# Two residual additions of a graph network move from GpSimd to VectorE

### What does this kernel compute?

```
xc = transpose(h)                                   # features x nodes
c  = relu(bn1(conv1d(xc, conv1_w, 0)))
c  = bn2(conv1d(c, conv2_w, 8))                     # 17 taps along the nodes
x_conv = transpose(relu(c + xc))                    # c + xc: the residual
...                                                 # x_nmp: messages weighted by exp(-dist)
gi = concat(x_conv, x_nmp) @ w_ih.T + b_ih;  gh = xc.T @ w_hh.T + b_hh
r, z = sigmoid(gi_r + gh_r), sigmoid(gi_z + gh_z)
out = (1 - z) * tanh(gi_n + r * gh_n) + z * h
```

### What does the change do?

GpSimd loses `he` and `ho`. VectorE gets both, `he` between the four `cc` operations and the copy `dlt`, `ho` between `nm0` and the statistics of `x3`; the two waits for them in front of `hq` and `cv` go. The loop of VectorE, ScalarE and TensorE is also cut at another place: the order of each engine's instructions is otherwise the same, but VectorE's pass now begins with `hq` (it began with the statistics of `x2`), ScalarE's with `ht_hi` (`xn_hi`), TensorE's with the transposes of `xh3` (the fourth tap of Q).

```diff
@@ GpSimd
-                if on[1]:
-                    pool.wait_ge(S["pea_done"], k + 1)
-                    nc.gpsimd.tensor_tensor(he[:], parity(ht[:, p], 0), pe_sb[:, 0], ALU.add).then_inc(S["he_done"], 1)
...
-                if on[1]:
-                    pool.wait_ge(S["peb_done"], k + 1)
-                    nc.gpsimd.tensor_tensor(ho[:], parity(ht[:, p], 1), pe_sb[:, 1], ALU.add).then_inc(S["ho_done"], 1)
@@ VectorE
...
                 if on[0]:
+                    dve.wait_ge(S["pea_done"], k)
+                    nc.vector.tensor_tensor(he[:], parity(ht[:, q], 0), pe_sb[:, 0], ALU.add).then_inc(S["he_done"], 1)
                     dve.wait_ge(S["l_psum"], k)
                     nc.vector.tensor_copy(dlt[:], DLT).then_inc(S["dlt_done"], 1)
...
+                if on[0]:
+                    dve.wait_ge(S["peb_done"], k)
+                    nc.vector.tensor_tensor(ho[:], parity(ht[:, q], 1), pe_sb[:, 1], ALU.add).then_inc(S["ho_done"], 1)
                 if on[1]:
                     dve.wait_ge(S["x3_done"], k + 1)
                     bn(x3[:, s], st3, S["st3_done"])
...
-                if on[0]:
-                    dve.wait_ge(S["conv2_done"], k)
-                    dve.wait_ge(S["ho_done"], k)
-                    nc.vector.scalar_tensor_tensor(ho[:], CQ, bns_n[:], ho[:], ALU.mult, ALU.add).then_inc(S["hq_done"], 1)
```

More of the change, by code:

```diff
@@ L432, in body @@
                 p, q = s % 2, (s + 1) % 2
+                if on[1]:
+                    act.wait_ge(S["ht_psum"], k + 1)
+                    nc.scalar.activation(ht_hi[:, p], XA[:], ACT.Relu).then_inc(S["ht_hi_done"], 1)
+                    act.wait_ge(S["ht_psum"], k + 1)
+                    nc.scalar.activation(ht[:, p], XA[:], ACT.Relu).then_inc(S["ht_done"], 1)
                 if on[0]:
@@ L542, in body @@
                     nc.scalar.activation(self1[:], GH[:], ACT.Copy).then_inc(S["self1_done"], 1)
[L543 to L547, removed]
             steps(act, body)
@@ L615, in body @@
                 p, q = s % 2, (s + 1) % 2
+                if on[-1]:
+                    dve.wait_ge(S["conv2_done"], k - 1)
+                    nc.vector.scalar_tensor_tensor(ho[:], CQ, bns_n[:], ho[:], ALU.mult, ALU.add).then_inc(S["hq_done"], 1)
+                if isinstance(k, int) and k == 0:
+                    sum_taps()
+                if on[1]:
+                    dve.wait_ge(S["a1_done"], k + 1)
+                    dve.wait_ge(S["self1_done"], k + 1)
+                    dve.wait_ge(S["ns_done"], k + 1)
+                    for g in range(G):
+                        last = nc.vector.scalar_tensor_tensor(pre[:, g], XC[:, g], ns_out[:, g:g + 1], self1[:, g], ALU.mult, ALU.add)
+                    last.then_inc(S["pre_done"], 1)
@@ new lines, in body @@
+                if on[3]:
+                    dve.wait_ge(S["deg_done"], k + 3)
+                    nc.vector.tensor_scalar(deg0[:], deg[:], 0.0, None, ALU.is_equal).then_inc(S["deg0_done"], 1)
+                    dve.wait_ge(S["deg_done"], k + 3)
+                    nc.vector.tensor_scalar(pind[:, 0:4], deg[:], 1.0, DEG_EPS, ALU.add, ALU.add).then_inc(S["pind_done"], 1)
+                if on[-1]:
+                    dve.wait_ge(S["hq_done"], k - 1)
+                    nc.vector.scalar_tensor_tensor(parity(cv, 1), CR, bns[:, 1:2], ho[:], ALU.mult, ALU.add).then_inc(S["cv_done"], 1)
@@ new lines, in body @@
+                if on[0]:
+                    dve.wait_ge(S["ht_done"], k)
+                    nc.vector.tensor_tensor(ht_lo[:, q], ht[:, q], ht_hi[:, q].bitcast(f32),
+                                            ALU.subtract).then_inc(S["ht_lo_done"], 1)
+                if on[3]:
+                    dve.wait_ge(S["deg0_done"], k + 3)
+                    nc.vector.tensor_tensor(pind[:, 4:8], deg[:], deg0[:], ALU.add).then_inc(S["pind_done"], 1)
+                if on[-1]:
+                    dve.wait_ge(S["conv2_done"], k - 1)
+                    nc.vector.scalar_tensor_tensor(parity(cv, 0), CQ, bns[:, 1:2], he[:], ALU.mult, ALU.add).then_inc(S["cva_done"], 1)
@@ new lines, in body @@
+                if on[3]:
+                    dve.wait_ge(x_loaded[p], (u + 2) * 16)
+                    bn(x_in[:, p], st0, S["st0_done"])
+                if on[-1]:
+                    dve.wait_ge(S["xn_hi_done"], k - 1)
+                    nc.vector.tensor_tensor(xn_lo[:], GI[:], xn_hi[:].bitcast(f32), ALU.subtract).then_inc(S["xn_lo_done"], 1)
+                    dve.wait_ge(S["cva_done"], k - 1)
+                    dve.wait_ge(S["xc_hi_done"], k - 1)
+                    nc.vector.scalar_tensor_tensor(xc_lo[:], cv[:], 0.0, xc_hi[:].bitcast(f32), ALU.max,
+                                                   ALU.subtract).then_inc(S["xc_lo_done"], 1)
@@ new lines, in body @@
+                if on[3]:
+                    dve.wait_ge(S["st0_done"], k + 3)
+                    aggregate(st0, mv0, S["mv0_done"])
+                if on[2]:
+                    if isinstance(k, int):
+                        dve.wait_ge(S["loads_first"], N_FIRST * 16)
+                    dve.wait_ge(S["rsd_done"], k + 2)
+                    nc.vector.tensor_tensor(dm[:], rsd[:, 0:4], mask_cols(k + 1), ALU.mult).then_inc(S["dm_done"], 1)
+                if on[3]:
+                    dve.wait_ge(S["pind_done"], 2 * (k + 3))
+                    nc.vector.tensor_scalar(deg0[:], deg0[:], -1.0, 1.0, ALU.mult, ALU.add).then_inc(S["is0_done"], 1)
+                    dve.wait_ge(S["mv0_done"], k + 3)
+                    nc.vector.tensor_scalar(pin0[:], mv0[:, :, 1], LN_EPS, None, ALU.add).then_inc(S["pin0_done"], 1)
@@ new lines, in body @@
+                if on[-2]:
+                    dve.wait_ge(S["ot_psum"], k - 2)
+                    if not isinstance(k, int) or u + p - 2 > 0:
+                        dve.wait_ge(x_stored[q], (u + p - 2) * 16)
+                    nc.vector.scalar_tensor_tensor(x4[:, q], XB, -1.0, x3[:, (s + 1) % 4], ALU.add, ALU.add).then_inc(S["x4_done"], 1)
+                if on[1]:
+                    dve.wait_ge(S["spl_done"], k + 1)
+                    nc.vector.scalar_tensor_tensor(sp[:], pre[:], 0.0, sp_l[:], ALU.max, ALU.add).then_inc(S["sp_done"], 1)
+                    dve.wait_ge(S["sp_done"], k + 1)
+                    nc.vector.tensor_tensor(x2[:], x1[:], sp[:], ALU.add).then_inc(S["x2_done"], 1)
@@ new lines, in body @@
+                if isinstance(k, int) and k == -1:
+                    constants()
+                if on[2]:
+                    if isinstance(k, int):
+                        dve.wait_ge(S["loads_first"], N_FIRST * 16)
+                    dve.wait_ge(S["w0_done"], k + 2)
+                    for g in range(G):
+                        last = nc.vector.scalar_tensor_tensor(y0[:, g], b0_bc[:], rsd[:, g:g + 1], XA[:, g], ALU.mult, ALU.add)
+                    last.then_inc(S["y0_done"], 1)
@@ L890, in body @@
                 p, q = s % 2, (s + 1) % 2
[L891 to L901, removed]
-                if on[1]:
-                    pe.wait_ge(S["r_lo_done"], k + 1)
-                    nc.tensor.transpose(DRT, flat(dr).bitcast(f32), ident[:]).then_inc(S["r_psum"], 1)
-                if on[3]:
-                    pe.wait_ge(S["z1_done"], k + 3)
-                    pe.wait_ge(S["z1b_done"], k + 3)
-                    transposes(XA, z1).then_inc(S["z1t_psum"], 1)
-                if on[1]:
-                    taps_q(7, 8)
-                    pe.wait_ge(S["cs_lo_done"], k + 1)
-                    pe.wait_ge(S["pea_done"], k + 1)
-                    pe.wait_ge(S["peb_done"], k + 1)
-                    taps_r(0, 2)
[L915 to L919, removed]
-                    pe.wait_ge(S["z1t_done"], k + 3)
-                    per_graph(GH, lambda g: z1t[:, g], lambda g: w1ns[:]).then_inc(S["w1_done"], 1)
-                if on[1]:
-                    pe.wait_ge(S["dlt_done"], k + 1)
-                    pe.wait_ge(S["drt_done"], k + 1)
-                    nc.tensor.matmul(flat(XB), dlt[:], flat(drt), start=True, stop=True).then_inc(S["dist_done"], 1)
-                    taps_r(2, 9).then_inc(S["conv2_done"], 1)
-                if on[3]:
-                    pe.wait_ge(S["y1_done"], k + 3)
-                    per_graph(XC, lambda g: adj_t[:, (s + 2) % 4, g], lambda g: y1[:, g]).then_inc(S["a1_done"], 1)
                 if on[2]:
@@ L1003, in body @@
                     pe.wait_ge(S["peb_done"], k + 2)
-                    taps_q(0, 3)
+                    taps_q(0, 4)
+                if on[3]:
+                    wait(pe, S["dlt_done"], k + 2)
+                    pe.wait_ge(S["h2_done"], k + 3)
+                    per_graph(GR, lambda g: h2[:, g], lambda g: adj_t[:, (s + 2) % 4, g]).then_inc(S["a2_done"], 1)
+                if on[2]:
+                    taps_q(4, 7)
+                if on[3]:
+                    pe.wait_ge(S["z2t_done"], k + 3)
```

(29 more changed lines are left out.)

### What does the profiler show before the change?

One profiled execution on the slowest core, in us unless ns is written; L12 is line 12 of the kernel. 1 busy time (PEld: TensorE's weight loads), 2 busy tenths in 40 slices (PEclk: granted clock), 3 DMA queues, 4 the chain that ended last, 5 costly groups with the idle time before them and its releaser, 6 DMA issues.

```text
span 993.5 us, 20310 instructions
## 1 busy us (share of the span) xinstructions
PE 915.5 (92%) x6496; PEld 838.8 (84%) x6496; DVE 888.5 (89%) x3538; ACT 744.7 (75%) x1698; POOL 327.2 (33%) x302
## 2 busy tenths in 40 slices
PE   2479999999999999999999999999999999999995
PEld 2368998898889988989989888898988999989984
DVE  4688999999999998999999999899989999998854
ACT  1457787788878778887877887787788778778764
POOL 3323343333334432323433332343323244332210
PEclk9869999999999999999999999999999999999998
DMA  5000011110101110010111101011100011100000
GB/s 159 6 17 22 23 33 33 33 33 12 33 23 32 32 32 23 20 32 22 32 32 32 30 13 32 22 32 32 32 14 30 21 32 32 32 12 12 12 12 21
DMA packets 53349, 28.27 MB, mean 28 GB/s; under 512 B 2464, under 2 KB 53024, under 8 KB 53152
## 3 DMA queue, kind: packets, MB, share of 16 engines
q1 hardware_dynamic: 53280, 27.55, 9.4%
HBM read 19.15 MB, written 8.39 MB: 28 GB/s over the span
## 4 chain that ended last, share of the span: by engine, by line
DVE 39%; PE 34%; ACT 21%; issue 4%; SPq 1%; POOL 1%; DMA 0%; DVEq 0%; ACTq 0%
ACT xh L427 9%; DVE cc L670 5%; PE bank_a L849 4%; DVE st L598 4%; PE bank_c L855 3%; ACT drt L525 3%; PE bank_a L855 3%; DVE stc L598 3%; PE bank_rb L980 2%; DVE u L638 2%; ACT z1t L518 2%; DVE t L627 2%; DVE x L647 2%; DVE vn L703 2%; DVE rn L692 2%
## 5 line engine op out<-in xcount | busy, mean ns | idle before, releaser
L862 PE MATMUL bank_conv<-c_hi,w_hi 128*128 128x264 f32 (+1 forms) x544 | 161.2, 296 | 4.4 <-DVE c_lo L621 4.4
L385 POOL TENSOR_TENSOR x2b<-x,b_bc 128x512 f32<-128x512 f32 x32 | 41.2, 1289 | 352.7 <-DVE x L831 352.7
L863 PE MATMUL bank_conv<-c_lo,w_hi 128*128 128x264 f32 (+1 forms) x544 | 156.4, 288 | 0.0
L864 PE MATMUL bank_conv<-c_hi,w_lo 128*128 128x264 f32 (+1 forms) x544 | 156.1, 287 | 0.0
L862 PEld LDWEIGHTS bank_conv<-c_hi,w_hi 128*128 128x128 f32 x544 | 102.9, 189 | 9.6 <-DVE c_lo L621 7.1
L863 PEld LDWEIGHTS bank_conv<-c_lo,w_hi 128*128 128x128 f32 x544 | 102.7, 189 | 2.4
L864 PEld LDWEIGHTS bank_conv<-c_hi,w_lo 128*128 128x128 f32 x544 | 102.5, 188 | 0.0
L598 DVE BATCH_NORM_STATS2 st<-x 128x6 f32<-128x128 f32 x384 | 83.0, 277 | 9.1 <-issue 9.0
L863 PE MATMUL bank_conv<-cs_lo,w_hi 128*128 128x256 f32 x288 | 82.2, 285 | 0.0
L862 PE MATMUL bank_conv<-cs_hi,w_hi 128*128 128x256 f32 x288 | 82.0, 285 | 0.0
L864 PE MATMUL bank_conv<-cs_hi,w_lo 128*128 128x256 f32 x288 | 81.9, 284 | 0.0
(11 more groups left out here) (211 smaller groups left out, 3055.1 us busy)
## 6 DMA issues: line engine op xcount, KB each, us to landing
x_in<-in_x SPq DMA_DIRECT2D x32, 256.0 KB, 2.9
adj_in<-in_adj SPq DMA_DIRECT2D x32, 256.0 KB, 3.2
out<-x SPq DMA_DIRECT2D x32, 256.0 KB, 2.3
w_raw<-in_conv_t SPq DMA_DIRECT2D x1, 1088.0 KB, 6.9
w_raw<-in_ih_t SPq DMA_DIRECT2D x1, 384.0 KB, 6.7
w_raw<-in_hh_t SPq DMA_DIRECT2D x1, 192.0 KB, 6.4
b_bc<-in_rows SPq DMA_DIRECT2D x2, 64.0 KB, 2.9
w<-in_w_t SPq DMA_DIRECT2D x1, 64.0 KB, 2.9
```

The lines of the kernel that those rows point to most:

```text
L385: nc.gpsimd.tensor_tensor(x2b[:], x2[:], b2_bc[:].unsqueeze(1).broadcast_to([P, G, P]), ALU.add).then_inc(S["x2b_done"], 1)
L862: nc.tensor.matmul(dst, w_hi[:, w], hi, start=start, stop=False)
L863: nc.tensor.matmul(dst, w_hi[:, w], lo, start=False, stop=False)
L864: return nc.tensor.matmul(dst, w_lo[:, w], hi, start=False, stop=stop)
```

### How long did it take before?

| what | value |
|---|---|
| time, median of 3 (lowest, highest) | 995.28 us (994.2, 995.3) |
| the profiled execution: time, its span | 995.4 us, 993.5 us |
| busy: TensorE, VectorE, ScalarE, GpSimd | 915.5 (92%), 888.5 (89%), 744.7 (75%), 327.2 (33%) us |
| chain that ended last: VectorE, TensorE, ScalarE, GpSimd | 39%, 34%, 21%, 1% |
| `he` on GpSimd, 32 of them | 24.4 us busy, idle before it 114.9 us, for `pe_sb` |
| `ho` on GpSimd, 32 of them | 24.3 us busy, no idle before it |
| VectorE idle before the statistics of line 598, no release recorded | 9.0 us, 5 times |

### Faster or slower?

Change in run time: +0.68%.

The changed kernel takes 1001.5 us (median of four, 1000.72 to 1003.36) where the kernel before, run beside it, takes 995.29: a ratio of 1.0068, interval 1.005 to 1.0085. It is slower by about 6.2 us. The profiled execution took 1002.0 us, with a span of 1000.2. Lines of the page after: the span, busy time by engine, the instruction queue of the DMA engines, the chain that ended last.

A forecast was written before the change was run, and what follows sets the result against it. VectorE was taken to set the pace together with TensorE. Time given back against the added operations made 0 to -2.5 us over 32 steps, with the loop cut neutral: 992.8 us predicted, range 984 to 1002.

The forecast's parts named there:

- GpSimd's `he` and `ho` hold up VectorE: VectorE's `cc` and `nm` beside GpSimd's `he` and `ho`: moving these gives back at least 0.35 and 0.25 us a step.
- each addition costs 0.40 us on VectorE: Two 256-column operations added to VectorE: estimated 0.40 us each, from 0.45 us for 288 columns; 0.35 net of overlap.
- the sum of the two is 0 to -2.5 us: Over 32 steps: `he` against time returned gives about nothing to -0.08 us each; the wait before `m3` absorbs `ho`.
- `cc` might be slow for another reason: VectorE's `cc`: slow for a reason other than `he`, nothing returned there, 0.40 us a step on the path, 1008 us.
- the one on the loop cut: VectorE's new loop end: equally dense stretch beside a TensorE wait, counted neutral, some us either way; old pauses cost 9.0 us.

### Why was the prediction wrong?

The measured outcome has one main cause: VectorE's loop was cut at another place, and its loop ends (five branches back to the loop's start) became dearer: the steps that hold them take 19.6 us more than ordinary steps, instead of 8.2, so 11.4 us more. With the new cuts alone and the additions left on GpSimd the kernel took 1004.43 us, 9.4 above the kernel before; with the additions alone and the old cuts it took 991.46, 3.6 below. With VectorE's cut alone moved, and those of ScalarE and TensorE left where they were, it took 1001.52, all of the changed kernel's time.

Point by point, as the prediction had it:

- That GpSimd's `he` and `ho` hold up VectorE, and that their end gives back at least 0.35 us at `cc` and 0.25 at `nm`, was right within a few hundredths. `cc` fell from 455 to 344 ns each (four of them: 0.44 us), `nm` from 370 to 153 (0.22 us). The longest `cc` took 843 ns before and 349 after.
- That each addition costs 0.40 us on VectorE was right: 420 and 419 ns.
- That the sum of the two is 0 to -2.5 us was right in sign and too small: an ordinary step became 0.18 us shorter, where at most 0.08 was forecast, and the additions alone made the kernel 3.6 us faster (991.46 us, where the prediction had 992.8 for the whole). What gives the other 0.1 us a step was not followed up.
- That `cc` might be slow for another reason, the way in which the kernel would end near 1008 us, did not happen. The kernel was slower for a reason outside that rival.
- The step that failed is the one on the loop cut: "the new one lies in an equally dense stretch, though beside a wait of TensorE. I count it as neutral". The prediction had called the cut its uncertain part, "with some us either way", but put it into the sum at nothing; it measured 9.4 us by itself. How dense the stretch is says little. Three things decide what a loop end costs, and the new cut was worse in each.
  - How much VectorE work is queued when the branch is reached. The time from the branch to the first instruction is about 3 us in either kernel, but four `y` of 1.11 us covered part of it before and one `ot` of 0.69 after, so the pauses in front of the pass rose from 9.0 to 12.3 us in all.
  - Who waits behind it. After the change TensorE needs `pre`, one of the first results of a pass, and stood still for it up to 2.8 us a pass, 15.8 us in all instead of 2.8. At three of five loop ends its granted clock then fell to about half for some 4 us.
  - Where the pass begins in the program. The changed loop begins at instruction 566 of VectorE's block, shortly in front of a fetch border (a place where the next instructions have to be fetched first). That gave a second pause, 4.4 us in five passes, and five more packets on the instruction queue. With 36 idle increments ahead of the loop the second pause was gone (1000.06 us).

The 11.4 us can be split by comparing loop ends with and without each part. With the 36 increments, so with the first pause alone, and without its one clock dip, the five loop ends cost 14.3 us: 6.1 more than before the change. Of that, the pause's own growth in that run is 2.8 us (11.8 against 9.0); the rest goes with TensorE's wait. The second pause adds 2.8 us, less than its 4.4. The three clock dips add 2.5. The split leans on one profiled execution of each kernel.

The check on that reading: with the same order of work and the cut only two groups later, behind four queued `pre`, and the loop at a good place of the program, the kernel took 993.39 us; at a bad place of the program, 30 instructions earlier, 1009.56. None of the new cuts beat the old one, with which the additions took 991.46.

The clue stood in the profile before: five pauses of VectorE, 9.0 us, with no release recorded. The chain in order of time names the loop's branch ahead of each of them and the work that ran meanwhile; the prediction read the sum and not that chain.

### What carries over to other kernels?

A loop's end is an operation with a price and a place. Before moving one, look in the chain at the branch, at what the engine still has queued behind it, and at who waits for the first results of the next pass; end a pass behind a long group of operations whose results others already can use. When a change to the work also shifts a program by some instructions, time the shift by itself (idle increments ahead of the loop do it), or a gain of 3.6 us can hide behind a loss of 9.4.

An operation on GpSimd can be paid on VectorE: compare the mean of a VectorE group with its median and longest (here `cc`: 455, 345 and 843 ns), and see what ran on GpSimd in the long ones.

### What did the runs show of the hardware?

VectorE's branch back took 2.7 to 3.2 us to the first instruction in every pass looked at, with each of the three cuts. ScalarE's took 0.2 to 0.3 us in each of five passes before (in one, branch at 526.7, first instruction at 526.9), GpSimd's 0.2 us, and TensorE showed no pause at its loop's end. Counted in the trace before, a pass is 525 instructions on VectorE, 234 on ScalarE, 49 on GpSimd and 1676 on TensorE (812 weight loads, 812 matmuls and 52 others). The Trainium skill, in "Runtime: NRT & Kernel Launch", section "Instruction fetch mechanics", says that the instruction memory of most engines holds 32 KiB, 512 instructions, and TensorE's 2048, and that a taken branch to a target outside the window stops execution until the target has been fetched. The trace agrees: only the engine whose pass is longer than its figure stops. No run here shortened VectorE's pass below 512, so the threshold itself was not tried.

The fetch border was found at instruction 574 of VectorE's block: a pass that begins at 566 stops at its ninth instruction, one that begins at 572 at its third, for 2.0 to 2.3 us where nothing is queued, and one that begins at 602 not at all near its start. The kernels with that second stop moved 55 or 56 packets over the instruction queue, those without it 50 to 52.

A wait of TensorE of 2.4 us or more sometimes cost it its clock for some 4 us and sometimes did not: three of five loop ends after the change, one of five with the 36 increments, all five where the two pauses were longest and TensorE waited 3.2 to 3.5 us. What tells these apart is open.

While GpSimd added two 256-column tensors, 0.75 us, one of four `cc` on VectorE grew to 843 ns at most, and a 4-column operation ended as GpSimd's ended. The Trainium skill, in "SBUF — State Buffer", section "SBUF: two separate sides", says that VectorE and GpSimd share a pair of ports, which a GpSimd operation or a VectorE operation in a two-port mode or with two SBUF inputs takes for the whole instruction, and that the other fully blocks meanwhile. The two rows agree with that (the 4-column operation has two such inputs; in which mode `cc` ran no run shows), and their going with the move, in the run of the additions alone too (`cc` 343 ns, `nm` 153), bears it out.
